# Layer 0's last stage as one unrolled pipeline, its rows and columns kept in SBUF

## What was changed

The last stage of layer 0 is written out for all groups without loops. The normalised rows stay in SBUF from `conv0` on and serve as the running sum. All ten loads of expert outputs are issued before any wait, the two vectors and the weight behind the first two. ScalarE weights the expert rows, VectorE adds them a group at a time; GpSimd adds beta to x in place. The transposed columns stay in SBUF, and the walk copies them from there. `conv0` also drops two waits and unrolls TensorE's turns.

```diff
@@ overlapped
+def overlapped(engine, p, ahead_first=False, unrolled=False):
...
-    with engine.Fori(0, G - 2) as h:
+    def turn(h):
         start(h + 1, h + 2)
         p.middle(h + 1)
         p.behind(h)
         p.late(h + 1)
+
+    if unrolled:
+        for h in range(G - 2):
+            turn(h)
+    else:
+        with engine.Fori(0, G - 2) as h:
+            turn(h)
@@ convolve0
-def convolve0(c, logits):
+def convolve0(c, logits, z):
...
-        z = sb("z", [P, J, D])
...
-                sp.dma_start(group_rows(d["z2"], g), z[:, :, :]).then_inc(z_saved, 16)
-            sp.wait_ge(z_saved, 16 * G + 16)
+                sp.dma_start(group_rows(d["z2"], g), z[:, bass.ds(g * J, J), :]).then_inc(z_saved, 16)
+            sp.wait_ge(z_saved, 16 * G)
...
-            overlapped(pe, Part())
+            overlapped(pe, Part(), unrolled=True)
...
-                    vec.wait_ge(z_saved, g * 16 + 16)
-                    vec.wait_ge(z_flipped, g * J + 1)
                     for j in range(J):
-                        norm.apply(vec, z[:, j, :], c.x[:, g * J + j, :], g * J + j).then_inc(z_ready, 1)
+                        norm.apply(vec, z[:, g * J + j, :], c.x[:, g * J + j, :], g * J + j).then_inc(z_ready, 1)
@@ RowNorm (new), finish_layer0 (its old body is shown above)
+class RowNorm:
+    def __init__(self, c, sb, prefix):
+        self.c = c
+        self.stats = sb(f"{prefix}_stats", [P, J, 6])
+        self.m = sb(f"{prefix}_moment", [P, 4, J])
+        self.mean2 = sb(f"{prefix}_mean2", [P, NT])
+        self.var = sb(f"{prefix}_var", [P, NT])
+        self.std = sb(f"{prefix}_std", [P, NT])
+        self.rstd = sb(f"{prefix}_rstd", [P, NT])
+        self.shift = sb(f"{prefix}_shift", [P, NT])
+        self.step, self.var_ready, self.std_ready, self.ready = c.sems(
+            prefix, "step", "var_ready", "std_ready", "ready")
+    def moments_of(self, vec, g, rows):
+        st, m, part = self.stats, self.m, slice(g * J, g * J + J)
+        step = Chain(vec, self.step, g * 6)
+        for j in range(J):
+            last = vec.bn_stats(st[:, j, :], rows(j))
+        step(last)
+        step(vec.tensor_tensor(self.mean2[:, part], st[:, :, 1], st[:, :, 4], ALU.add))
+        step(vec.tensor_tensor(m[:, 0, :], st[:, :, 2], st[:, :, 5], ALU.add))
+        step(vec.tensor_tensor(m[:, 1, :], st[:, :, 1], st[:, :, 4], ALU.subtract))
+        step(vec.tensor_tensor(m[:, 2, :], m[:, 1, :], m[:, 1, :], ALU.mult))
+        vec.scalar_tensor_tensor(out=self.var[:, part], in0=m[:, 2, :], scalar=D / 4.0, in1=m[:, 0, :],
+                                 op0=ALU.mult, op1=ALU.add).then_inc(self.var_ready, 1)
+    def root(self, act, g):
+        part = slice(g * J, g * J + J)
+        act.wait_ge(self.var_ready, g + 1)
+        act.activation(self.std[:, part], self.var[:, part], ACT.Sqrt, bias=self.c.eps[:, 0:1],
+                       scale=1.0 / D).then_inc(self.std_ready, 1)
+    def scales_of(self, vec, g):
+        part = slice(g * J, g * J + J)
+        step = Chain(vec, self.step, g * 6 + 5)
+        vec.wait_ge(self.std_ready, g + 1)
+        step(vec.reciprocal(self.rstd[:, part], self.std[:, part]))
+        vec.scalar_tensor_tensor(out=self.shift[:, part], in0=self.mean2[:, part], scalar=-0.5,
+                                 in1=self.rstd[:, part], op0=ALU.mult, op1=ALU.mult).then_inc(self.ready, 1)
+    def wait(self, engine, g):
+        engine.wait_ge(self.ready, g + 1)
+    def apply_act(self, act, out, row, t):
+        return act.activation(out, row, ACT.Identity, bias=self.shift[:, t:t + 1], scale=self.rstd[:, t:t + 1])
+def finish_layer0(c, r, total, z_cols):
 
 
     own, sb = stage(c, "finish0")
     with own:
         d = c.dram
+        norm_a, norm_b = RowNorm(c, sb, "finish0a"), RowNorm(c, sb, "finish0b")
         gamma = sb("gamma", [P, D])
         beta = sb("beta", [P, D])
         w = sb("w", [P, KD, D])
         b = sb("b", [1, D])
+        share = sb("share", [P, 2, NT, D])
+        z = sb("z", [P, NT, D])
+        h = sb("h", [P, NT, D])
+        share_in = c.sems("finish0", *(f"share_in{g}" for g in range(G)))
+        (w_in, norm_in, beta_in, weighed, halved, summed, y_ready, x_beta, y_scaled, x_ready, z_ready, flipped,
+         cols_ready, product, h_ready, h_saved) = c.sems(
+            "finish0", "w_in", "norm_in", "beta_in", "weighed", "halved", "summed", "y_ready", "x_beta", "y_scaled",
+            "x_ready", "z_ready", "flipped", "cols_ready", "product", "h_ready", "h_saved")
         block = own.enter_context(c.nc.Block())
+        FLIP, OUT = (0, 1, 2), (4, 5, 6, 7)
+        def rows_of(g):
+            return slice(g * J, g * J + J)
 
         @block.sync
         def _(sp):
+            for g in range(G):
+                for k in range(2):
+                    half = d["expert_out"][k * NP:k * NP + NP, :]
+                    sp.dma_start(share[:, k, rows_of(g), :], group_rows(half, g)).then_inc(share_in[g], 16)
+                if g == 0:
+                    sp.dma_start(beta[:, :], all_rows(d["L0_ffn_beta"])).then_inc(beta_in, 16)
+                    sp.dma_start(gamma[:, :], all_rows(d["L0_ffn_gamma"])).then_inc(norm_in, 16)
+                    sp.dma_start(w[:, :, :], chunked(d["w_p1_t"])).then_inc(w_in, 16)
+                    sp.dma_start(b[:, :], one_row(d["L1_gnn_bp1"])).then_inc(w_in, 16)
+            for g in range(G):
+                sp.wait_ge(h_ready, (g + 1) * J)
+                sp.dma_start(group_rows(d["h"], g), h[:, rows_of(g), :]).then_inc(h_saved, 16)
+            sp.wait_ge(h_saved, 16 * G)
 
         @block.gpsimd
         def _(pool):
+            pool.wait_ge(beta_in, 16)
+            for g in range(G):
+                pool.tensor_tensor(c.x[:, rows_of(g), :], c.x[:, rows_of(g), :],
+                                   beta[:, :].unsqueeze(1).to_broadcast([P, J, D]), ALU.add).then_inc(x_beta, 1)
+        @block.scalar
+        def _(act):
+            def weigh(g):
+                act.wait_ge(share_in[g], 32)
+                for k in range(2):
+                    for t in range(g * J, g * J + J):
+                        act.activation(share[:, k, t, :], share[:, k, t, :], ACT.Copy,
+                                       scale=r.weight[:, k, t:t + 1]).then_inc(weighed, 1)
+            def first_norm(g):
+                norm_a.wait(act, g)
+                for t in range(g * J, g * J + J):
+                    norm_a.apply_act(act, total[:, t, :], total[:, t, :], t).then_inc(y_ready, 1)
+            def second_norm(g):
+                norm_b.wait(act, g)
+                for t in range(g * J, g * J + J):
+                    norm_b.apply_act(act, z[:, t, :], c.x[:, t, :], t).then_inc(z_ready, 1)
+            def columns_of(t):
+                act.wait_ge(flipped, t + 1)
+                act.copy(z_cols[:, :, t * P:t * P + P], split_columns(c.bank[FLIP[t % len(FLIP)]])
+                         ).then_inc(cols_ready, 1)
+            def hidden(g):
+                columns_of(g * J)
+                for t in range(g * J, g * J + J):
+                    if t + 1 < g * J + J:
+                        columns_of(t + 1)
+                    act.wait_ge(product, t + 1)
+                    act.activation(h[:, t, :], c.bank[OUT[t % len(OUT)]][:, 0:D], ACT.Relu).then_inc(h_ready, 1)
+            weigh(0)
+            norm_a.root(act, 0)
+            weigh(1)
+            for g in range(G):
+                first_norm(g)
+                if g > 0:
+                    second_norm(g - 1)
+                if g + 1 < G:
+                    norm_a.root(act, g + 1)
+                if g + 2 < G:
+                    weigh(g + 2)
+                if g > 0:
+                    hidden(g - 1)
+                norm_b.root(act, g)
+            second_norm(G - 1)
+            hidden(G - 1)
+        @block.vector
+        def _(vec):
+            def collect(g):
+                vec.wait_ge(weighed, g * 2 * J + J)
+                vec.tensor_tensor(total[:, rows_of(g), :], total[:, rows_of(g), :], share[:, 0, rows_of(g), :],
+                                  ALU.add).then_inc(halved, 1)
+                vec.wait_ge(weighed, g * 2 * J + 2 * J)
+                vec.wait_ge(halved, g + 1)
+                vec.tensor_tensor(total[:, rows_of(g), :], total[:, rows_of(g), :], share[:, 1, rows_of(g), :],
+                                  ALU.add).then_inc(summed, 1)
+                vec.wait_ge(summed, g + 1)
+                norm_a.moments_of(vec, g, lambda j: total[:, g * J + j, :])
+            def add(g):
+                vec.wait_ge(y_ready, (g + 1) * J)
+                if g == 0:
+                    vec.wait_ge(norm_in, 16)
+                vec.tensor_tensor(total[:, rows_of(g), :], total[:, rows_of(g), :],
+                                  gamma[:, :].unsqueeze(1).to_broadcast([P, J, D]), ALU.mult).then_inc(y_scaled, 1)
+                vec.wait_ge(y_scaled, g + 1)
+                vec.wait_ge(x_beta, g + 1)
```

(74 more changed lines are left out.)

## What the kernel has to compute

```python
# layer 0, x is after graph convolution and mixer
xn = _layernorm(x)                            # "z2" in the kernel
sel = take_along_axis(expert_out, topk_idx)   # two of 16 experts for each row
moe = sum(topk_w[..., None] * sel, axis=2)
y = xn + moe
x = x + (y - mean(y)) / sqrt(var(y) + EPS) * gamma + beta
# layer 1
xn = _layernorm(x)                            # its transpose is "z3_cols"
h1 = relu(xn @ Wp1.T + bp1)                   # "h", gathered edge by edge next
...                                           # mixer on xn, three graph steps, 8 experts
```

## Where the time went without the edit

| what | value |
|---|---|
| median of 3 runs | 3419.37 us (3418.04 to 3422.64) |
| span of the profiled execution | 3422.7 us |
| last scatter of expert outputs issued | 1074.88 us |
| first load of the stage issued | 1085.04 us |
| first weighted sum on VectorE | 1096.97 us |
| first column copy of the last product part | 1217.11 us |
| granted TensorE clock, 1080 to 1240, in each stretch of 20 us | 0.50 |
| TensorE busy, 1200 to 1220 | 16.79 of 20 us |
| DMA share, 1100 to 1120 and 1180 to 1200 | 0.74 and 0.18 |

### Profiler output for the unedited kernel

The page is one execution under the profiler, slowest core; times in us unless marked ns, Lnnn a source line. Parts: engine busy times, 40 slices in busy tenths (PEclk is TensorE's granted clock), DMA queues, the critical chain, the costliest instruction groups (busy, mean ns, idle before and its releaser), DMA issues. The chain is left out here.

```text
span 3422.7 us, 33372 instructions
## 1 busy us (share of the span) xinstructions
PE 1546.8 (45%) x6396; PEld 1071.1 (31%) x6396; DVE 1477.7 (43%) x3661; ACT 482.5 (14%) x1295; POOL 2070.4 (60%) x2124
## 2 busy tenths in 40 slices
PE   3357554484995654456657700000573000044671
PEld 2124343373995332233334300000331000033660
DVE  5446555335122525555443334433544443446323
ACT  2002111121232311100002100000220000023120
POOL 3767777612553137777766777776377777740561
PEclk9668776766997557655556555555655555556795
DMA  6655555513546246666655666665266656620336
GB/s 229 230 196 177 182 181 173 176 63 101 160 128 194 98 147 220 227 209 218 206 190 171 203 210 204 207 210 179 85 208 203 210 200 210 208 94 33 123 119 211
DMA packets 239819, 598.42 MB, mean 175 GB/s; under 512 B 55158, under 2 KB 129684, under 8 KB 239764
## 3 DMA queue, kind: packets, MB, share of 16 engines
q0 software_dynamic: 98624, 268.04, 27.3%
q1 hardware_dynamic: 141140, 329.78, 25.9%
HBM read 331.42 MB, written 266.24 MB: 175 GB/s over the span
## 5 line engine op out<-in xcount | busy, mean ns | idle before, releaser
L527 DVE SCALAR_TENSOR_TENSOR walk_state<-walk_state,walk_mark,walk_ring 128x256 f32<-128x256 f32 x1680 | 813.1, 484 | 1016.3 <-DMA walk_ring<-a,walk_idx 620.6
L500 POOL DMA_INDIRECT walk_ring<-a,walk_idx x840 | 810.3, 965 | 306.9 <-issue 183.2
L500 POOL DMA_INDIRECT walk_ring<-z,walk_idx x420 | 457.3, 1089 | 194.2 <-issue 91.5
L500 POOL DMA_INDIRECT walk_ring<-h,walk_idx x420 | 410.2, 977 | 187.1 <-issue 98.2
L576 PE MATMUL bank<-ident,walk_state 128*128 128x128 f32 x8 | 2.5, 412 | 808.4 <-DVE walk_state L527 808.4
L576 PEld LDWEIGHTS bank<-ident,walk_state 128*128 128x128 f32 x8 | 1.1, 189 | 810.9 <-DVE walk_state L527 810.9
L1583 PE MATMUL bank<-experts_cols,experts_up_w 128*128 128x128 f32 x1496 | 195.5, 283 | 17.7 <-SPq L1548 9.4
L1583 PEld LDWEIGHTS bank<-experts_cols,experts_up_w 128*128 128x128 f32 x1496 | 184.5, 199 | 19.7 <-issue 16.2
L1600 PE MATMUL bank<-experts_down_w,experts_hidden 128*128 128x256 f32 x736 | 183.2, 387 | 0.1
L1641 DVE TENSOR_TENSOR experts_result<-bank,experts_down_b 128x256 f32<-128x256 f32 x120 | 50.9, 424 | 290.3 <-PE bank L1600 290.3
L1525 POOL DMA_INDIRECT expert_out<-experts_result,experts_idx x120 | 118.5, 987 | 90.4 <-DVE experts_result L1641 64.8
(11 more groups left out here) (386 smaller groups left out, 2697.6 us busy)
## 6 DMA issues: line engine op xcount, KB each, us to landing
state<-walk_state SPq DMA_DIRECT2D x240, 896.0 KB
walk_ring<-a,walk_idx POOLq DMA_INDIRECT x840, 3.0
walk_mix_cols<-z_cols SPq DMA_DIRECT2D x20, 640.0 KB, 6.9
finish_y_in<-expert_out SPq DMA_DIRECT2D x20, 640.0 KB
experts_up_w<-in_L_ffn_w SPq DMA_DIRECT2D x22, 512.0 KB, 8.0
experts_down_w<-in_L_ffn_w SPq DMA_DIRECT2D x22, 512.0 KB, 5.8
walk_ring<-z,walk_idx POOLq DMA_INDIRECT x420, 3.6
walk_ring<-h,walk_idx POOLq DMA_INDIRECT x420, 3.2
```

What stands on the lines that cost most here:

```text
L500: pool.indirect_dma_start(ring[:, j, :], None, table[:, :], bass.IndirectOffsetOnAxis(idx[:, h, j:j + 1], 0)).then_inc(arrived[j], 16)
L527: vec.scalar_tensor_tensor(out=state[:, j, :], in0=state[:, (j - 1) % RING, :], scalar=mark[:, h, j:j + 1], in1=ring[:, j, :], op0=join, o ...
```

## Expected

TensorE at its lower clock with ScalarE's ordered list sets the pace; lead-in 44, periods 29, 25, 23, 21 and 17.6 us end the stage near 159 instead of 150, plus 2 for GpSimd: 3430 us, range 3415 to 3443.

## Timing with the edit

New time over old: 1.0034, so close to no change.

The changed kernel takes 3429.27 us (median of 9 runs, 3421.46 to 3432.86), the kernel before 3417.99 us in the same comparison (9 runs, 3407.71 to 3422.64). The ratio is 1.0034, 95% interval 1.0021 to 1.0046: slower by about 11.6 us, between 7 and 16.

A forecast was written before the change was run, and what follows sets the result against it.

The forecast's parts named there:

- The sum: Layer 0's last stage, from its first load: ends near 159 us instead of 150, plus 2 us for GpSimd's additions.
- the lead-in without GpSimd's additions: Last stage, first load to first column copy of a product part: near 44 us instead of 40.
- the additions: GpSimd's five additions of beta, back to back early in the last stage, meeting small VectorE additions: 2 us added.
- the four periods: Last stage, from one group's product part to the next: about 29, 25, 23 and 21 us.
- a group's product part: Last stage, first column copy to last Relu of a group: matmuls stay, so it keeps its 17.6 us.
- The way to a faster kernel: Rival: TensorE granted full clock in unbroken product parts, each about 8 us shorter, 3390 us; faster by over 0.2% had 0.16.
- The weighting on ScalarE: Last stage: ten activations a group moved from VectorE, 4.5 to 5 us, put ahead of the product part where TensorE waits.
- the first term: Last stage's lead-in of 44 us: loads, then weighting, collecting and moments in series for three groups.
- The first convolution: The change's part in the first convolution: priced at nothing.
- The column loads from SBUF in layer 1: Columns loaded from SBUF: priced at nothing.

## Looking back

### Why the prediction was right

**The direction and the size.** Forecast was 3430 us, 10 to 11 above the kernel before; measured was 3429.27, with 1.0034 (1.0021 to 1.0046), about 11.6 us more. The sum was made from the one stage, forecast to grow from 150 to 161 us; it grew from 149.7 to 163.2 us. Five kernels bear out that the stage's length sets the time: the changed one, the one with the weighting back on VectorE, the one with GpSimd's additions made one at a time, the one without them, and the one with both undone had stages 13.4, 9.2, 6.8 and 3.5 us longer and 3.7 us shorter than the old one, and times 11.6, 8.5, 4.4, 3.4 and 0.0 us above the kernel before (each ratio less one, times 3420, give or take about 4 us). The order is the same; the last agrees only at the edge of its interval.

That the sum came so close is in part luck, because its errors cancel: the lead-in without GpSimd's additions was put 4.2 us too high, the additions 7.9 us too low and the four periods together 2.2 us too high (98 forecast, 95.8 measured). Of the two causes that it named, it took the smaller for the larger: undone alone, the weighting took 4.3 us off the stage and the additions 9.9.

**What sets the pace.** It was said that a group's product part (25 tiles in five such parts, TensorE beside ScalarE's copies and Relus) keeps its 17.6 us, and that dropped reloads, the dropped write of the columns and the unrolled turns are off its path. Right: 1160.47 to 1178.07 is 17.6 us after, and TensorE was granted 0.50, its lower level (1.2 GHz), in the changed stage too (1132 to 1150, with 16.79 of 18 us busy). The way to a faster kernel, a granted clock at its full level in these parts, did not occur.

**The weighting on ScalarE.** It was forecast to push the product parts apart, with periods of 29, 25, 23 and 21 us. They were 28.2, 24.2, 22.6 and 20.7 (before: 23.7, 23.7, 23.4 and 21.2). One block of ten weighting activations takes 4.1 us, and ScalarE's ordered list holds it ahead of the product part while TensorE waits. Four of the five blocks stand in the lead-in and one in the first period; none is in the second. With the weighting back on VectorE alone, the first period fell to 25.3 us, but the second rose to 25.3, and the stage fell by 4.3 us to 158.9; with GpSimd's additions gone as well the weighting is worth 7.2 us. What keeps these periods above 23.7 us without any weighting on ScalarE was not in the forecast: the new list takes the root of the second norm behind the product part instead of in its middle, VectorE stands idle until then, and ScalarE waits 2.40 us for VectorE's next moments. That is read from the trace; no run moves the root back.

**The main cause was mis-sized.** The main cause of the slowdown is that GpSimd's additions hold VectorE back. The lead-in was forecast as 44 us for loads, weighting, sums and moments plus 2 us for GpSimd's additions of beta, now run back to back. It was 49.7 us, and 39.8 us with those additions left out. So the first term was 4 us too large and the additions cost 9.9 us, not 2. Without them the stage took 153.2 instead of 163.2 us and the kernel was 3.4 us slower than before (1.0010, 1.0000 to 1.0021) instead of 11.6. The profile before showed one small VectorE addition per group that met one GpSimd addition and grew from about 0.17 to 1.27 us, in four of five groups (the 1051 ns on which the forecast went is the mean of all five):

```profile
1113.92 2.88 POOL L1727 TENSOR_TENSOR finish_x_beta<-x_acc,finish_beta 128x1280 f32<-128x1280 f32 x1 [19.26 <-DVE x_acc L1810]
...
1115.56 1.27 DVE L173 TENSOR_TENSOR finish_finish0b_moment<-finish_finish0b_stats 128x10 f32<-128x10 f32 x1
```

The step that failed was to size the loss by these short meetings. Run back to back, the five additions meet VectorE's operations one after another: the two summing passes took 3.43 and 3.97 instead of 1.49 us each, and three small operations 0.96, 2.80 and 2.80 instead of 0.17.

What this is, in the traces: a VectorE operation that reads two tensors from SBUF waits for GpSimd's running addition to end. The batch-norm statistics, with one input, took 1.74 us for five beside GpSimd against 1.73 without, and ScalarE's block of weighting, two thirds of it beside GpSimd, 4.10 against 4.09. Loads landing at 334 GB/s did nothing to VectorE. The Trainium skill, page "SBUF — State Buffer", section "Who interferes with whom", states that a VectorE instruction with two SBUF inputs contends with a GpSimd instruction that reads SBUF, and that DMA does not contend with engines; its section "Summary: rules for kernel authors" states that the one that issues second is blocked until the first finishes. This case's traces agree on each of the three, for DMA as far as VectorE and ScalarE go: passes of 1.49 us and a weighting block of 4.09 us under loads at 334 GB/s.

**What was gained.** The new loads let the first group start early: weighting began 6.2 us after the first load, where the first weighted sum before began after 11.9. Not all of that comes from issuing the loads at once: before, the weight and the vectors were loaded first and the group's own three pieces from 1087.13 on, 2.1 us after the first load; now the group's two pieces go first. The runs do not separate these. With both losses undone, the weighting on VectorE and no additions on GpSimd, the lead-in was 34.4 instead of 40.0 us and the stage 146.0 us, 3.7 below the old one, with what follows the lead-in 2.0 us longer. In time that was not to be seen: 1.0000 (0.9989 to 1.0010).

**The first convolution** was priced at nothing. With that part of the change alone the time was 1.0004 (0.9994 to 1.0013) of the kernel before. Its stretch, from its first gather to the first GpSimd instruction of the routing, was shorter in each profile (91.7 us in that run, 100.3 in the one profile before), and why the time doesn't show it stays open. The column loads from SBUF in layer 1 were priced at nothing too; no run takes them alone, and a few us there would not show beside the scatter of what follows the stage (2170.8 to 2189.1 us with the new loads, 2182.2 and 2184.8 with the old).

### What to carry to other kernels

Before work is given to GpSimd so that it "runs early and aside", look at which operations of VectorE with two SBUF inputs it will run beside, and count every meeting: each costs up to the whole GpSimd instruction. Work moved to an engine that looks idle (ScalarE, 14% busy over the kernel) can cost up to its full length if that engine's list puts it ahead of what the slowest engine waits for (here 2.9 of 4.1 us in the first period). In such a list, see too which other engine waits for a small step that stands behind a long part. The new loads helped only the lead-in here: the product parts behind it kept their 17.6 us.

### What the runs showed of the hardware that was not expected

Short VectorE operations suffer most: an operation on five columns, 0.17 us alone, took 2.80 us beside GpSimd, nearly the whole 2.88 us of one addition. The loss is on both sides: GpSimd's five additions took 16.7 us back to back beside VectorE's first group (mean 3373 ns) and 14.4 us one at a time (mean 2883 ns), so VectorE's passes held them up as well. TensorE stayed at its lower level (0.50, 1.2 GHz) through product parts of 17.6 us in which it was busy for 16.79 of 18 us.
